# A routed feed-forward kernel: experts chosen from logits, softmax beside the choice, x's second chunk in halves

### What does this kernel compute?

```python
logits = xf @ gate_w.T                       # xf: rotated x, 4096 x 512; 8 experts
scores = softmax(logits)
topv, topi = top_k(scores, 2)
gates = topv / topv.sum(-1, keepdims=True)
offset = zeros(E)
for j in range(2):
    mask = one_hot(topi[:, j], E)
    loc_in = cumsum(mask, axis=0) - 1 + offset
    locs.append(take_along_axis(loc_in, topi[:, j:j+1], axis=1)[:, 0])
    offset = offset + mask.sum(axis=0)
valid = loc < cap                            # cap = 1024
disp[topi * cap + loc] += xf * valid         # 8 x 1024 x 512
h = relu(einsum('ecd,ehd->ech', disp, fc1_w) + fc1_b)     # H = 2048
eo = einsum('ech,ehd->ecd', h, fc2_w) + fc2_b
out = x + sum_k(eo[slot_k] * gates_k * valid_k)
```

### Which lines change?

- The experts are chosen from the logits (one reduction adds their high and low parts); before, from the softmax's scores. The first choice is masked with -1e30. GpSimd subtracts the maximum and sums, ScalarE takes the exponentials, and VectorE makes the gates at the end, from the sum and the second's exponential.
- x's second chunk is loaded in two halves of 256 features; fc1's biases are loaded after x, transposed after the logits and copied by ScalarE.
- TensorE transposes the identity, unread, 3 times ahead of the first unit and twice after each of units 1 to 3.
- Block and position of a slot are found by adding and subtracting 3 * 2^22 in float32 in place of integer shifts and masks.
- GpSimd gathers 128 rows that nobody reads, ahead of the first real gather.
- Order: ScalarE casts T4 and B22 ahead of the copy of the first group's second product; TensorE runs the third group's first product inside `fc2(1)`; `fc2_end` takes two steps of blocks 0 and 1 ahead of the third.

```diff
-            sp.dma_start(b1_nat[:, :], fc1_b.rearrange("e a (t p) -> (e a t) p", p=P)).then_inc(b1_in, 16)
-            for c in range(1, CHUNKS):
+            for n in range(2):
+                half = slice(n * D // 2, (n + 1) * D // 2)
+                sp.dma_start(x_all[:, XC:2 * XC, half], x_tiles[:, XC:2 * XC, half]).then_inc(x_in[1][n], 16)
+            for c in range(2, CHUNKS):
                 tiles = slice(XC * c, XC * (c + 1))
                 sp.dma_start(x_all[:, tiles, :], x_tiles[:, tiles, :]).then_inc(x_in[c][0], 16)
+            sp.dma_start(b1_nat[:, :], fc1_b.rearrange("e a (t p) -> (e a t) p", p=P)).then_inc(b1_in, 16)
...
+            mx, v2 = st[:, 0, :], st[:, 3, :]
+            pool.wait_ge(masked, 1)
+            pool.tensor_tensor(dl[:, :, :], score[:, :, :], mx.unsqueeze(2).to_broadcast([P, TJ, E]), ALU.subtract
+                               ).then_inc(shifted, 1)
+            pool.wait_ge(exps_ready, 1)
+            link(pool.tensor_tensor(ex_sums[:, :, 0:4], ex[:, :, 0:4], ex[:, :, 4:8], ALU.add))
+            link(pool.tensor_tensor(ex_sums[:, :, 4:6], ex_sums[:, :, 0:2], ex_sums[:, :, 2:4], ALU.add))
+            pool.wait_ge(counts_ready, 1)
+            pool.tensor_tensor(gate_parts[:, 0, :], v2, mx, ALU.subtract).then_inc(shifted, 1)
+            link(pool.tensor_tensor(gate_parts[:, 2, :], ex_sums[:, :, 4], ex_sums[:, :, 5], ALU.add))
+            pool.tensor_scalar(gate_parts[:, 2, :], gate_parts[:, 2, :], 1.0, None, ALU.add).then_inc(sums_made, 1)
+            pool.indirect_dma_start(
+                rows[:, SB - 1, :], None, x_rows,
+                bass.IndirectOffsetOnAxis(ap=part_i[:, 0:1], axis=0)).then_inc(idle_in, 16)
+            pool.wait_ge(idle_in, 16)
             pool.wait_ge(slots_ready, 1)
...
+                    if G == 0:
+                        y_high(0, T4, 4, y21)
+                        y_high(0, B22, 0, y22)
                     act.wait_ge(p6_done, G + 1)
                     if G:
                         act.wait_ge(c12_done, G)
                     act.activation(s2[:, :], running(G), ACT.Copy).then_inc(s2_ready, 1)
-                    if G == 0:
-                        y_high(0, T4, 4, y21)
-                        y_high(0, B22, 0, y22)
...
-            link(dve.tensor_copy(lg_low[:, :, :], logits_hl[:, :, 1, :]))
-            link(dve.tensor_tensor(lg[:, :, :], logits_hl[:, :, 0, :], lg_low[:, :, :], ALU.add))
-            link(dve.reduce_max(mx, lg[:, :, :], X))
-            dve.tensor_tensor(dl[:, :, :], lg[:, :, :], per_e(mx), ALU.subtract).then_inc(shifted, 1)
-            dve.wait_ge(exps_ready, 1)
-            link(dve.reduce_sum(sm, ex[:, :, :], X))
-            link(dve.reciprocal(sm, sm))
-            link(dve.tensor_tensor(score[:, :, :], ex[:, :, :], per_e(sm), ALU.mult))
-
+            link(dve.tensor_reduce(lg[:, :, :], logits_hl.rearrange("p j a e -> p j e a"), X, ALU.add))
             first_bc = first_f[:, :].unsqueeze(1).to_broadcast([P, TJ, E])
-            for k, (v, w) in enumerate(((v1, w1m), (v2, w2m))):
+            for k, (v, w, from_) in enumerate(((mx, w1m, lg[:, :, :]), (v2, w2m, score[:, :, :]))):
...
                 if k == 0:
-                    link(dve.scalar_tensor_tensor(score[:, :, :], hot_k, -2.0, score[:, :, :], ALU.mult, ALU.add))
+                    dve.scalar_tensor_tensor(score[:, :, :], hot_k, -1e30, lg[:, :, :], ALU.mult, ALU.add).then_inc(masked, 1)
+                    dve.wait_ge(masked, 1)
...
-            link(dve.tensor_scalar(slot_i[:, :], slot1[:, :, :].rearrange("p k j -> p (k j)"), -1.0, None, ALU.add))
-            dve.tensor_scalar(q_i[:, :], slot_i[:, :], 7, None, ALU.arith_shift_right)
-            link(dve.tensor_scalar(b_i[:, :], slot_i[:, :], P - 1, None, ALU.bitwise_and))
-
-            dve.tensor_copy(q_f[:, :, :].rearrange("p k j -> p (k j)"), q_i[:, :])
-            link(dve.tensor_copy(b_f[:, :, :].rearrange("p k j -> p (k j)"), b_i[:, :]))
+            link(dve.tensor_scalar(slot_t[:, :, :], slot1[:, :, :], -0.5 * (P + 1), 1.0 / P, ALU.add, ALU.mult))
+            link(dve.tensor_scalar(block_f[:, :, :], slot_t[:, :, :], float(3 << 22), -float(3 << 22), ALU.add, ALU.add))
+            dve.tensor_scalar(q_f[:, :, :], slot_t[:, :, :], float(3 << 22), 1.0 - float(3 << 22), ALU.add, ALU.add)
+            link(dve.scalar_tensor_tensor(b_f[:, :, :], block_f[:, :, :], -float(P), slot1[:, :, :], ALU.mult, ALU.add))
...
+            def turn_ident(count):
+
+                for n in range(count):
+                    pe.transpose(xp_all[:, 0:P], ident[:, :], ident[:, :])
+
+            turn_ident(3)
...
+                    elif u == Q + Q // 2:
+                        pe.wait_ge(x_in[1][1], 16)
...
+                if 1 <= u <= LAG:
+                    turn_ident(2)
                 if u == LAG - 1:
-                    pe.wait_ge(b1_in, 16)
                     pe.wait_ge(grot_ready, 1)
-                    pe.transpose(b1_ps, b1_nat[:, :], ident[:, :]).then_inc(b1_T, 1)
...
+                if between is not None:
+                    p1(between)
                 pe.wait_ge(w2_ready, v + 1)
...
+                for n in (N, N + 1):
+                    pe.wait_ge(w2_ready, version(n) + 1)
+                    pe.wait_ge(h_ready, n + 1)
+                    add_step(n, 0)
+                for n in (N, N + 1):
+                    add_step(n, 1)
+                pe.wait_ge(w2_ready, version(N + 2) + 1)
+                pe.wait_ge(h_ready, N + 3)
+                for b in range(2):
+                    add_step(N + 2, b).then_inc(eo_done, 1)
+                for b in range(2, SB):
+                    add_step(N, b)
+                    add_step(N + 1, b)
+                    add_step(N + 2, b).then_inc(eo_done, 1)
...
                     if g:
-                        fc2(N - 1)
-                    if G == 1:
-                        p1(G + 1)
+                        fc2(N - 1, 2 if G == 1 else None)
```

More of the change, by code:

```diff
@@ L121, in program @@
         grot_hl = sb("grot_hl", [P, Q, 2 * E], F32R, where=early)
-        lg_low = sb("lg_low", [P, TJ, E], where=early)
         lg = sb("lg", [P, TJ, E], where=early)
@@ L135, in program @@
         ex = sb("ex", [P, TJ, E], where=early)
+        ex_sums = sb("ex_sums", [P, TJ, E], where=early)
+        gate_parts = sb("gate_parts", [P, 6, TJ], where=early)
         score = sb("score", [P, TJ, E], where=early)
@@ L146, in program @@
         slot1 = sb("slot1", [P, TOPK, TJ], where=early)
-        slot_i = sb("slot_i", [P, TOPK * TJ], I32, where=early)
-        q_i = sb("q_i", [P, TOPK * TJ], I32, where=early)
-        b_i = sb("b_i", [P, TOPK * TJ], I32, where=early)
+        slot_t = sb("slot_t", [P, TOPK, TJ], where=early)
+        block_f = sb("block_f", [P, TOPK, TJ], where=early)
         q_f = sb("q_f", [P, TOPK, TJ], BF16, where=early)
@@ L196, in program @@
         x_in0 = [sem(f"x_in0_{q}") for q in range(Q)]
-        x_in = [x_in0] + [[sem(f"x_in{c}")] for c in range(1, CHUNKS)]
+        x_in = [x_in0] + [[sem(f"x_in{c}_{n}") for n in range(2 if c == 1 else 1)] for c in range(1, CHUNKS)]
         x0_in = [sem(f"x0_in{b}") for b in range(2 * SB)]
@@ L210, in program @@
         gates_ready, gates_stored = sem("gates_ready"), sem("gates_stored")
+        idle_in, masked, sums_made = sem("idle_in"), sem("masked"), sem("sums_made")
         hot_t_ready, hots_p_ready = sem("hot_t_ready"), sem("hots_p_ready")
@@ L359, in _ @@
             pool.iota(base_i[:, :], pattern=[[CAP, E]], base=0, channel_multiplier=0).then_inc(consts_ready, 1)
-            pool.iota(value[:, :, :], pattern=[[1, P], [0, 2]], base=0, channel_multiplier=0,
+            pool.iota(value[:, :, :], pattern=[[1, P], [0, 2]], base=1, channel_multiplier=0,
                       allow_small_or_imprecise_dtypes=True)
@@ L479, in _ @@
             keep_logits(CHUNKS - 1)
-            act.wait_ge(shifted, 1)
-            act.activation(ex[:, :, :], dl[:, :, :], ACT.Exp).then_inc(exps_ready, 1)
             w1_high_parts(0, 0)
@@ L488, in _ @@
             ins.then_inc(diag_ready, 1)
+            act.wait_ge(shifted, 1)
+            act.activation(ex[:, :, :], dl[:, :, :], ACT.Exp).then_inc(exps_ready, 1)
+            act.wait_ge(b1_T, 1)
+            act.activation(b1T[:, :], b1_ps, ACT.Copy).then_inc(b1_kept, 1)
             act.wait_ge(consts_ready, 2)
@@ L495, in _ @@
                                ).then_inc(hots_p_ready, 1)
+            act.wait_ge(shifted, 2)
+            act.activation(gate_parts[:, 1, :], gate_parts[:, 0, :], ACT.Exp).then_inc(exps_ready, 1)
             def w1_high(G):
@@ L712, in _ @@
                               ).then_inc(grot_ready, 1)
[L713 to L719, removed]
             def turn_w1(G, tiles=(0, 1)):
@@ L756, in _ @@
                                   ).then_inc(xT_ready, 1)
+                if u == 2 * Q:
+                    dve.wait_ge(consts_ready, 2)
+                    dve.tensor_copy(part_f[:, :], part_i[:, :]).then_inc(part_ready, 1)
```

(42 more changed lines are left out.)

### Where does the old version spend its time?

The page is one execution under the profiler, slowest core; times in us unless marked ns, Lnnn a source line. Parts: engine busy times, 40 slices in busy tenths (PEclk is TensorE's granted clock), DMA queues, the critical chain, the costliest instruction groups (busy, mean ns, idle before and its releaser), DMA issues.

```text
span 1424.3 us, 18010 instructions
## 1 busy us (share of the span) xinstructions
PE 1377.4 (97%) x6154; PEld 1129.6 (79%) x6154; DVE 1058.2 (74%) x1598; ACT 705.1 (50%) x1056; POOL 310.6 (22%) x322
## 2 busy tenths in 40 slices
PE   8488999999999999999999999999999999999997
PEld 5367888888888888888888888888888888888885
DVE  6897879686886778686896878777796868855443
ACT  5445445545464455554464445554455454644442
POOL 1054303321025202241033201251032200220021
PEclk9799999999999999999999999999999999999999
DMA  8666575566466564476466564575555533543232
GB/s 293 234 161 154 117 153 154 166 121 150 91 188 156 119 127 133 142 162 137 92 178 164 106 139 117 156 170 132 99 170 145 114 78 67 153 120 68 51 109 67
DMA packets 448684, 194.15 MB, mean 136 GB/s; under 512 B 398432, under 2 KB 400617, under 8 KB 446674
## 3 DMA queue, kind: packets, MB, share of 16 engines
q1 hardware_dynamic: 426466, 125.98, 40.0%
q0 software_dynamic: 22128, 67.03, 15.1%
HBM read 153.21 MB, written 39.98 MB: 136 GB/s over the span
## 4 chain that ended last, share of the span: by engine, by line
PE 93%; DVE 2%; ACT 1%; DMA 1%; issue 1%; POOL 1%; another core or an unknown queue 0%; SPq 0%; POOLq 0%; ACTq 0%
PE ps L1210 15%; PE ps L1206 15%; PE ps L1214 15%; PE ps L1181 14%; PE ps L1182 14%; PE ps L1183 14%; PE ps L1126 1%; PE ps L1198 1%; PE ps L1197 1%; PE ps L1199 1%; PE ps L1108 1%; PE ps L1109 1%; DMA x_all<-in_x 1%; POOL h L371 0%; DMA h<-in_x,gather_row 0%
## 5 line engine op out<-in xcount | busy, mean ns | idle before, releaser
L1181 PE MATMUL ps<-yc_hi,w1c_hi 128*128 128x512 f32 x896 | 350.2, 391 | 4.2 <-ACT s L606 2.2
L1182 PE MATMUL ps<-yc_lo,w1c_hi 128*128 128x512 f32 x896 | 349.4, 390 | 0.0
L1183 PE MATMUL ps<-yc_hi,w1c_lo 128*128 128x512 f32 x896 | 349.2, 390 | 0.0
L1206 PE MATMUL ps<-w_hi,h_hi 128*128 128x512 f32 x952 | 254.4, 389 | 0.0
L1210 PE MATMUL ps<-w_hi,h_lo 128*128 128x512 f32 x952 | 254.4, 389 | 0.0
L1214 PE MATMUL ps<-w_lo,h_hi 128*128 128x512 f32 x952 | 254.4, 389 | 0.0
L1206 PEld LDWEIGHTS ps<-w_hi,h_hi 128*128 128x128 f32 x952 | 178.7, 188 | 37.1
L1214 PEld LDWEIGHTS ps<-w_lo,h_hi 128*128 128x128 f32 x952 | 178.7, 188 | 37.1
L1210 PEld LDWEIGHTS ps<-w_hi,h_lo 128*128 128x128 f32 x952 | 178.7, 188 | 37.0
L1181 PEld LDWEIGHTS ps<-yc_hi,w1c_hi 128*128 128x128 f32 x896 | 168.5, 188 | 43.1 <-ACT s L606 2.6
L1183 PEld LDWEIGHTS ps<-yc_hi,w1c_lo 128*128 128x128 f32 x896 | 168.6, 188 | 35.2
(11 more groups left out here) (181 smaller groups left out, 1500.8 us busy)
## 6 DMA issues: line engine op xcount, KB each, us to landing
w_raw<-in_L_ffn_fc_w SPq DMA_DIRECT2D x232, 256.0 KB
w_raw<-in_L_ffn_fc_w SPq DMA_DIRECT2D x512, 64.0 KB
slots_dram<-x_blk POOLq DMA_DIRECT2D x28, 512.0 KB
x_blk<-slots_dram SPq DMA_DIRECT2D x224, 64.0 KB
out<-x_all SPq DMA_DIRECT2D x8, 1024.0 KB, 12.3
x_all<-in_x SPq DMA_DIRECT2D x7, 1024.0 KB, 13.3
b_bc<-in_L_ffn_fc_b POOLq DMA_DIRECT2D x8, 256.0 KB
x_all<-in_x SPq DMA_DIRECT2D x4, 256.0 KB, 4.1
```

The source lines that it names most:

```text
L1181: pe.matmul(bank, hi, yc_hi[:, y, q, :], start=first and q == 0, stop=False, skip_group_check=True)
L1182: pe.matmul(bank, hi, yc_lo[:, y, q, :], start=False, stop=False, skip_group_check=True)
L1183: ins = pe.matmul(bank, lo, yc_hi[:, y, q, :], start=False, stop=last and q == 1, skip_group_check=True)
L1206: pe.matmul(eo_s[:, b, :], h_hi[:, c, blk], w2_hi[:, w, :], start=False, stop=False, skip_group_check=True)
```

### How long did it take before?

| | |
|---|---|
| time, median of 3 runs | 1425.72 us (1422.69 to 1425.79) |
| the profiled execution's own time | 1426.31 us |
| its span | 1424.3 us |
| TensorE matmul busy | 1377.4 us (97%) |
| VectorE busy | 1058.2 us (74%) |
| ScalarE busy | 705.1 us (50%) |
| GpSimd busy | 310.6 us (22%) |
| mean granted TensorE clock | 0.989 of full speed |
| TensorE busy, 10 to 20 us | 9.13 of 10 us |
| TensorE busy, 50 to 60 us | 0.99 of 10 us, granted clock 0.50 |
| VectorE busy, 50 to 60 us | 9.40 of 10 us |
| TensorE busy, 120 to 130 us | 7.79 of 10 us, granted clock 0.83 |

### What was expected?

With TensorE 97% busy, only serial stretches could give: 2.8 (start) + 2.5 (choice) + 0.1 (slot rows) - 1.2 (copy) + 0.75 (product) + 0.7 (tail) = 5.65 us saved. Predicted 1420.0 us, range 1415 to 1425.

### Did it help?

Run time stayed within half a per cent, down by 0.42%.

The changed kernel took 1417.95 us (median of 7 runs, 1417.18 to 1420.01), the kernel before 1424.9 us (median of 7, 1422.08 to 1426.58). The ratio is 0.9958 (95% interval 0.9948 to 0.9968), so about 6.0 us less (4.6 to 7.4). The two medians are 7.0 us apart.

The account below looks back on a forecast made before the run.

Parts of the forecast that it names:

- The bound: Whole span: TensorE is 97% busy, so any gain must come from the serial stretches: reading x, choosing experts, first expert's start, tail.
- Start: Reading and transposing x: 2.3 us from faster steps, 0.5 from the earlier half, 2.8 in all, carried to the logits' end.
- Choice: From the logits' copy to the scores' maximum, 3.6 us: one addition of up to 1.0 stays, about 2.5 us go.
- Slot rows: Finding the slots' rows, ahead of the first expert: saves 0.1 us.
- The later copy: First expert: copy behind two casts, so the product at 107.08 starts near 108.6; a loss of about 1.2 us.
- half a step of slack: First expert, behind the later copy: slack that leaves a loss of about 1.2 us from the product's later start.
- Product inside the layer step, and tail: Earlier product saves the 0.75 us wait at 132.29; the reordered end hides the 0.69 us wait at 1407.66, counted as 0.7.
- feared its growth: Slow side: ScalarE's 5.84 us wait near 116 us grows, leaving TensorE idle and at half speed longer; then 1430 us.

### Why was the prediction right, and which terms were mis-sized?

**The outcome.** The kernel got faster by 6.0 us by the ratio of its runs (4.6 to 7.4); the medians are 1424.9 and 1417.95 us. The main cause is a shorter serial stretch before the first expert's products: 3.35 us in reading and transposing x (the last logits turned at 42.11 in place of 45.46 us), and 2.77 us in VectorE's choice of the experts (6.35 in place of 9.12 us from its first operation to the scan of the counts). With the start alone put back (no identity transposes, the second chunk in one load) the kernel took 3.4 us more than the changed one, with the softmax alone back in VectorE's chain 4.0 us more (2.84 us in the profile at the first second-layer step), and with the last steps and the third group's first product in their old places 1.6 us more (1.9 in the profile). Each of these carries an interval of about 2 us. They add up to 9.0 us, more than the gain; why was not isolated.

**The bound.** The prediction said that only serial stretches can give, since TensorE is busy 97% of the span. TensorE's busy time stayed (1377.4 to 1377.6 us). Comparing the start of the same work in both traces, 7.47 of the 8.56 us of lead are there at 135 us and 0.99 come in the last 20. That step was right.

**Start.** Forecast was 2.8 us: 2.3 because TensorE runs at full speed sooner, and 0.5 because the first half of the second chunk lands sooner. The three steps between the second chunk's first and fourth unit gave 2.35 us (5.11 to 2.76), as forecast, but the chunk's first unit came 1.70 us sooner, so the lead at the fourth was 4.05 us. Here one step of the forecast missed: the work behind was said to be bound by TensorE and to keep the lead, and 0.70 us of it went, 0.32 at the third chunk's first unit and 0.3 from 33 to 36 us. The two misses offset each other in part, and 3.35 us were left. With both parts put back together 2.71 us of this were lost; without the identity transposes alone 1.31, with the chunk in one load alone 0.55. The forecast gave the pace's whole gain to the identity transposes; in these traces the earlier half also goes with an earlier rise: with neither, a unit at 14.33 us still took 1.04 us; with the half alone, the unit at 13.31 took 0.74; with the identity transposes, all from 10.48 on took 0.60 to 0.66.

**Choice.** Forecast 2.5 us, measured 2.77. The reduction that adds the logits' halves was bounded by a 1.0 us one and took 0.69 us.

**Slot rows.** Forecast 0.1, measured 0.07 (6.12 to 6.19 of lead).

**Not foreseen, a loss behind the tables.** In the changed kernel's profile the last batch of matmuls over the one-hot tables ran at half speed, 1.89 us against 1.09 before, a loss of 0.80; the granted clock was 0.50 from 58 to 68 us. In the profiles of the six variants that were run, each the changed kernel with one part or two put back, it took 1.09 to 1.89 us. Its size changes from execution to execution, and whether the change brings it is open.

**The later copy.** The forecast was that the first group's third product starts 1.5 us late and that, with half a step of slack, 1.2 us stay. In the two profiles the wait was 1.54 us (5.22 of lead falls to 3.68), and then a further 1.20 went because its six matmuls ran at half speed after 1.89 us of idle time: 2.74 in all. The delay was right. The loss was mis-sized twice: no slack showed, since in the kernel without the identity transposes, where the clock stayed up, the whole 1.5 us stayed (the lead over the kernel before went from 1.08 to -0.46 and was -0.45 at the first second-layer step); and the forecast priced the wait and not the clock behind it. The clock did not fall every time: after 1.89 to 1.94 us of idle time the product ran at half speed in three profiles (the changed kernel, the old softmax, the old start) and at full speed in three. In two of the six, matmuls behind the next wait, of 0.78 us, ran at half speed too, 7 and 13 of them. The matmuls start 0.43 us apart at half speed and 0.23 at full. By the Trainium skill, page "TensorE: Matmul & The Clock Gate", section "Wait — 56ns, not 53.3ns?", 512-column matmuls start 426.7 ns apart cold and 215.7 ns warm; the trace agrees on the first and shows some 0.01 us more on the second.

**Product inside the layer step, and tail.** Forecast 0.75 and 0.7 us for running the third group's first product inside the second-layer step and for the reordered end; measured 0.91 and 1.03 when put back.

**Not foreseen, ScalarE late.** In the first expert's start ScalarE's second rotation began 2.30 us after the transposes it needs in the changed kernel, and 3.42 to 5.29 us after them in five of its six variants; in the kernel before, 0.04 us. From the row list to VectorE's sum behind the rotations it took 26.0 us with the 2.30, 25.8 with the 0.04, and up to 28.8 with the 5.29. So it cost next to nothing in the changed kernel's profile and up to 2.8 us in the variants'. Whether it does the same in other executions of the changed kernel no trace shows. Where it lies in the timed costs of the variants, those are not prices of the lines put back alone.

**Sum.** Forecast 5.65 us, timed 6.0. It came out close by terms that offset: the start, the choice, the product and the tail gave 1.3 us more than forecast (0.55 + 0.27 + 0.16 + 0.33), the tables' half speed took 0.8 and the copy 1.5 more. In the profiles the gain is 8.6 us, of which 4.1 is one ScalarE wait of 5.84 us in the second group of the profiled execution of before; without it 4.5 us are left (8.56 less 4.09), less than was forecast and just under the timed interval (4.6 to 7.4). The prediction took that wait as fixed and feared its growth; in the changed kernel's profile a wait at the same place was 1.90 us and free of cost. So part of the timed 6.0 us, perhaps 1.5, may be such waits, and the forecast owes some of its closeness to luck with them. The profiled execution of before took 1426.31 us, 1.4 above the median of its runs, and 31 further runs of that kernel lay between 1419.95 and 1426.85 us, so the wait is read as a part that varies from execution to execution; that reading is argued, since only one execution of before has a trace.

**What stays open.** With the copy put back ahead of the two casts TensorE gets its time back locally (2.43 in place of 3.63 us between two products) and yet the timed ratio stayed (0.9956 against 0.9958). In its profile ScalarE's late second rotation, 5.05 us, took 2.34 us. Whether the order changes how often or where such waits fall was not tested. Neither were the unread gather and the later load of the biases put back alone. In the profile the first real gather was 0.21 us shorter but began 1.01 us behind the row list in place of 0.49, so at the first gather no gain from the unread one shows.

### What carries over to other kernels?

Count a wait of TensorE ahead of its work twice: once for the idle time, and once for the matmuls behind it that may run at half speed (1.5 us and, in the changed kernel's profile, 1.2 us here; the second part came in three of six executions). In a kernel whose main body is bound by TensorE, look for gains in the serial head and the last microseconds, and follow the lead from stage to stage; each stage that shortens moves later work, with its clock and its DMA traffic, under other conditions. Before a long wait in one profile is given to a change, see how far the kernel's own runs spread, and look at what the program makes the engine wait for: the releaser that a profile names can be a later event (here the needed transposes had ended 2.30 us before ScalarE started, and the profile named the next ones).

### What did the runs show of the hardware?

- ScalarE had a wait on a releaser that the profile does not name ("remote") within the first 125 us in seven of the eight profiled kernels, in one of two places: among the first rotations (6.55 us with the copy first, 5.1 with the whole chunk, 5.3 with the old tail) or in the second group (5.84 in the kernel before, 1.90 in the changed one, 2.0 without identity transposes, 1.9 with the old softmax). Among the rotations ScalarE was late in three more profiles in which the profile named TensorE: 2.30 us after the transposes it needed in the changed kernel, 5.29 without identity transposes, 4.19 with the old start. Each of these delays ended within 8 us after a 0.02 MB packet on the instruction queue q8, which the profile does not assign to an engine. DMA queues of the kernel before from 114 to 115 us, and of the kernel with the copy first from 78 to 79 us (queue, kind: packets, MB, share):

```profile
q8 instruction: 1, 0.02, 8.9%
```

```profile
q8 instruction: 1, 0.02, 10.0%
```

  By the Trainium skill, page "Runtime: NRT & Kernel Launch", section "Instruction fetch mechanics", an engine's sequencer refills its instructions in blocks of 16 KiB over its own queue while it executes, and the cost is mostly hidden. The packet's size agrees. That these waits are such refills arriving late is a guess that the times allow and no run here shows. For it speaks that the late start among the rotations is at the same instruction in six kernels; against it, that packets of the same kind at 87 us in the kernel before and at 81 us with the old softmax had no delay of ScalarE behind them.
- The rise to full pace is not fixed to the program. With the same identity transposes, the fourth unit took 0.66 us from 8.84 us on in the changed kernel and 1.01 us from 9.45 us on in the kernel with the copy first.
- In the start the profile's granted clock and the durations disagree: from 10 to 18 us it reads 1.00 in the kernel before, while four transposes took 1.05 to 1.11 us until 16.7 us and 0.60 from 17.29 us on.
- TensorE could start on the first half of x's second chunk (0.5 MB) 1.24 us sooner than on the whole (10.48 against 11.72 us, in two executions), with 424 GB/s moved from 10 to 18 us in the changed kernel.
